# Edge passes of a graph network on one core: waits, leads and sources of the operands in the loop over groups

### What is the reference?

```python
# L0, three times: weighted sum over the edges of a node
m = f[src] * edge_w[:, None, None]
agg = jax.ops.segment_sum(m, dst, num_segments=n)
# L1: largest value over the edges of a node (by dst)
out = jax.ops.segment_max(e, dst, num_segments=x.shape[0])
# L3, three times: the same by src
agg = jax.ops.segment_max(e, src, num_segments=N)
```

### Which lines change?

The index of a gather is read from the array of all indices in SBUF, and the weight of an edge from `WE`; neither is loaded per group any more. The mask has a semaphore of its own, which VectorE waits for. GpSimd waits for `turned` of the group that used the slot before, in a loop written out in full. SyncE prefetches a mask once the scan of its slot is done, issues the store of group g + 1, and then waits for the landing of group g, with one semaphore for each half of `O`. TensorE's `forth` runs one group ahead instead of two, ScalarE's `scale` two instead of three.

```diff
--- before.py
+++ after.py
@@ -204,7 +204,6 @@
         place_hi, place_lo, pay_hi, pay_lo, oh_place, oh_pay, no_places, digit_tmp = carve(
             YBASE, *[((ET,), F32)] * 4, ((2, GT, ET), BF16), ((2, GT, 2, P), BF16), ((P + ET,), BF16), ((3, ET), I32))
         idxbuf = sb("idxbuf", [P, SETS, GT], I32)
-        wbuf = sb("wbuf", [P, SETS, GT])
         maskbuf = sb("maskbuf", [P, SETS, GT * P], BF16)
         ident = sb("ident", [P, P])
         iota_p = sb("iota_p", [P, 1])
@@ -1167,9 +1166,10 @@
             op0, op1 = ops
             with Stage(nc, name) as st:
                 got = gathered
-                ready = [st.sem(f"ready{q}") for q in range(SETS)]
-                names = ("scaled", "turned", "scanned", "back", "pairs", "o_free", "stored", "go_pool", "go_act", "go_sp")
-                scaled, turned, scanned, back, pairs, o_free, stored, go_pool, go_act, go_sp = (st.sem(n) for n in names)
+                mask_in = [st.sem(f"mask_in{q}") for q in range(SETS)]
+                stored = [st.sem(f"stored{b}") for b in range(2)]
+                names = ("scaled", "turned", "scanned", "back", "pairs", "o_free")
+                scaled, turned, scanned, back, pairs, o_free = (st.sem(n) for n in names)
                 fm = st.stack.enter_context(nc.psum_tensor(f"{name}_fm", [P, 2, 2, GT * P], F32))
                 em = st.stack.enter_context(nc.psum_tensor(f"{name}_em", [P, 2, 2, D], F32))
                 side = beside(st, name)
@@ -1179,45 +1179,38 @@
                     return side[engine](eng) if engine in side else ([], [])
 
                 out_rows = PR[0:EP, :].rearrange("(t p) d -> p t d", p=P)
-                uses = 3 if weighted else 2
                 block = st.block()
 
                 @block.sync
                 def _(eng):
-                    def prefetch(g, q):
-
-                        eng.dma_start(idxbuf[:, q, :], index[:, ds(g * GT, GT)]).then_inc(ready[q], 16)
-                        eng.dma_start(maskbuf[:, q, :], mask[0:1, ds(g * (GT * P), GT * P)].broadcast_to([P, GT * P])).then_inc(ready[q], 16)
-                        if weighted:
-                            eng.dma_start(wbuf[:, q, :], WE[:, ds(g * GT, GT)]).then_inc(ready[q], 16)
+                    def prefetch(g, q, turn):
+                        eng.wait_ge(scanned, g - SETS + 3)
+                        eng.dma_start(maskbuf[:, q, :], mask[0:1, ds(g * (GT * P), GT * P)].broadcast_to([P, GT * P])).then_inc(mask_in[q], 16)
+
+                    def store(g, q, turn):
+                        eng.wait_ge(pairs, g * 2 + 6)
+                        eng.dma_start(out_rows[:, ds(g * GT, GT), :], O[:, q % 2, :, 0:D]).then_inc(stored[q % 2], 16)
+
+                    def landed(g, q, turn):
+                        eng.wait_ge(stored[q % 2], turn * (SETS // 2 * 16) + (q // 2 * 16 + 16))
+                        eng.sem_inc(o_free, 1)
 
                     for q in range(SETS):
-                        prefetch(q, q)
-
-                    def store(g, q):
-                        eng.wait_ge(pairs, g * 2 + 6)
-                        eng.sem_inc(go_sp, 1)
-                        eng.dma_start(out_rows[:, ds(g * GT, GT), :], O[:, q % 2, :, 0:D]).then_inc(stored, 16)
-                        if not isinstance(g, int) or g + SETS < NG:
-                            prefetch(g + SETS, q)
-                        eng.wait_ge(stored, g * 16 + 16)
-                        eng.sem_inc(o_free, 1)
-
+                        eng.dma_start(maskbuf[:, q, :], mask[0:1, q * (GT * P):(q + 1) * (GT * P)].broadcast_to([P, GT * P])).then_inc(mask_in[q], 16)
                     early, late = beside_on("sync", eng)
-                    pipelined(NG, SETS, eng, *early, (lambda g, q, turn: store(g, q), 0), *late, flat=flat)
-                    if "sync_end" in side:
-                        side["sync_end"](eng)
+                    pipelined(NG, SETS, eng, *early, (lambda g, q, turn: None if isinstance(g, int) and g < SETS else prefetch(g, q, turn), SETS),
+                              (store, 1), (landed, 0), *late, flat=flat)
 
                 @block.gpsimd
                 def _(eng):
-                    def gather(g, q, turn):
-                        eng.wait_ge(ready[q], turn * (16 * uses) + 16 * uses)
-                        eng.sem_inc(go_pool, 1)
+                    for g in range(NG):
+                        q = g % SETS
+                        if g >= SETS:
+                            eng.wait_ge(turned, g - SETS + 1)
                         for k in range(GT):
+                            t = g * GT + k
                             eng.indirect_dma_start(G[:, q * GT + k, 0:D], None, T,
-                                                   bass.IndirectOffsetOnAxis(ap=idxbuf[:, q, k:k + 1], axis=0)).then_inc(got[q].sem, 16)
-
-                    pipelined(NG, SETS, eng, (gather, 0))
+                                                   bass.IndirectOffsetOnAxis(ap=index[:, t:t + 1], axis=0)).then_inc(got[q].sem, 16)
 
                 @block.tensor
                 def _(eng):
@@ -1243,7 +1236,7 @@
                             last.then_inc(back, 1)
 
                     early, late = beside_on("tensor", eng)
-                    pipelined(NG, SETS, eng, *early, (forth, 2), (hither, 0), *late, flat=flat)
+                    pipelined(NG, SETS, eng, *early, (forth, 1), (hither, 0), *late, flat=flat)
                     if "tensor_end" in side:
                         side["tensor_end"](eng)
 
@@ -1255,6 +1248,7 @@
                     eng.sem_inc(scanned, 1)
 
                     def scan(g, q, turn):
+                        eng.wait_ge(mask_in[q], turn * 16 + 16)
                         eng.wait_ge(turned, g + 1)
                         eng.wait_ge(pairs, g * 2 + 2)
                         eng.wait_ge(scanned, g + 2)
@@ -1276,7 +1270,8 @@
                     def scale(g, q, turn):
                         got[q].arrived(eng, turn * GT + GT)
                         for k in range(GT):
-                            last = eng.activation(G[:, q * GT + k, 0:D], G[:, q * GT + k, 0:D], ACT.Copy, scale=wbuf[:, q, k:k + 1])
+                            last = eng.activation(G[:, q * GT + k, 0:D], G[:, q * GT + k, 0:D], ACT.Copy,
+                                                  scale=WE[:, ds(g * GT + k, 1)])
                         last.then_inc(scaled, 1)
 
                     def evac(g, q, turn):
@@ -1286,7 +1281,7 @@
                             eng.activation(O[:, q % 2, 2 * pair:2 * pair + 2, 0:D], em[:, pair], ACT.Copy).then_inc(pairs, 1)
 
                     early, late = beside_on("scalar", eng)
-                    scaling = [(scale, 3)] if weighted else []
+                    scaling = [(scale, 2)] if weighted else []
                     pipelined(NG, SETS, eng, *early, *scaling, (evac, 0), *late, flat=flat)
             for q in range(SETS):
                 got[q].close(GT * ((NG - q + SETS - 1) // SETS))
```

### What does the profiler show before the change?

The page is one execution under the profiler, slowest core; times in us unless marked ns, Lnnn a source line. Parts: engine busy times, 40 slices in busy tenths (PEclk is TensorE's granted clock), DMA queues, the critical chain, the costliest instruction groups (busy, mean ns, idle before and its releaser), DMA issues. The chain is left out here.

```text
span 6921.8 us, 77457 instructions
## 1 busy us (share of the span) xinstructions
PE 3574.0 (52%) x17780; PEld 2926.9 (42%) x17780; DVE 3350.5 (48%) x7592; ACT 1790.9 (26%) x4041; POOL 3304.1 (48%) x3472
## 2 busy tenths in 40 slices
PE   5565555555555555655445552544454444644443
PEld 5554445554554443443323332443444344433342
DVE  6765444453554446666546666333343333433334
ACT  3444334442443331111222221211111111111111
POOL 4555355553555425544355553355534555245552
PEclk7666767777776777777666675656576666766665
DMA  4666456662665515555357773455534555245552
GB/s 121 189 184 190 119 160 176 173 179 90 178 178 164 161 43 147 161 150 148 105 145 204 204 211 88 124 161 163 164 100 133 164 169 164 85 140 164 166 164 77
DMA packets 968371, 1039.33 MB, mean 150 GB/s; under 512 B 303391, under 2 KB 846877, under 8 KB 968261
## 3 DMA queue, kind: packets, MB, share of 16 engines
q1 hardware_dynamic: 805076, 595.16, 29.3%
q0 software_dynamic: 163184, 442.91, 23.4%
HBM read 586.09 MB, written 449.35 MB: 150 GB/s over the span
## 5 line engine op out<-in xcount | busy, mean ns | idle before, releaser
L1217 POOL DMA_INDIRECT WORK<-table,idxbuf x2744 | 2598.8, 947 | 2785.5 <-DMA maskbuf<-low_src 929.2
L1262 DVE TENSOR_TENSOR_SCAN WORK<-maskbuf,WORK,e_fm 128x512 f32<-128x512 bf16 x1372 | 1679.0, 1265 | 1659.9 <-ACT WORK L1286 1270.5
L1232 PE MATMUL e_fm<-ident,WORK 128*128 128x128 f32 x5488 | 1149.2, 378 | 1665.0 <-DVE WORK L1262 648.1
L1232 PEld LDWEIGHTS e_fm<-ident,WORK 128*128 128x128 f32 x5488 | 948.4, 200 | 1823.4 <-issue 1269.8
L1286 ACT ACTIVATE WORK<-e_em 128x512 f32<-128x512 f32 x1372 | 784.2, 594 | 3256.3 <-remote 1468.9
L1241 PE MATMUL e_em<-ident,WORK 128*128 128x128 f32 x5488 | 1115.7, 367 | 812.6 <-ACT WORK L1286 481.2
L1241 PEld LDWEIGHTS e_em<-ident,WORK 128*128 128x128 f32 x5488 | 956.9, 197 | 886.3 <-ACT WORK L1286 487.8
L1279 ACT ACTIVATE WORK<-WORK,wbuf 128x256 f32<-128x256 f32 x1176 | 500.0, 498 | 482.7 <-DMA WORK<-table,idxbuf 443.2
L1614 POOL DMA_INDIRECT WORK<-table_attention,idxbuf x392 | 377.5, 963 | 291.2 <-DMA ARENA<-attention_masks 157.9
L854 DVE SCALAR_TENSOR_TENSOR ARENA<-e_rb,upto 128x128 bf16<-128x128 f32 x392 | 90.6, 287 | 695.7 <-remote 382.7
L1644 PE MATMUL att_o<-WORK 128*128 128x264 f32 x784 | 314.1, 569 | 0.0
(11 more groups left out here) (309 smaller groups left out, 4210.6 us busy)
## 6 DMA issues: line engine op xcount, KB each, us to landing
edge_results<-WORK SPq DMA_DIRECT2D x686, 512.0 KB
edge_results_attention<-WORK SPq DMA_DIRECT2D x98, 544.0 KB
WORK<-table,idxbuf POOLq DMA_INDIRECT x2744
maskbuf<-nst_dst SPq DMA_DIRECT2D x294, 128.0 KB
maskbuf<-low_src SPq DMA_DIRECT2D x294, 128.0 KB
ARENA<-dst_row SPq DMA_DIRECT2D x98, 256.0 KB
table<-ARENA SPq DMA_DIRECT2D x35, 640.0 KB, 3.2
maskbuf<-low_dst SPq DMA_DIRECT2D x98, 128.0 KB
```

The costliest lines, as they stand in the source:

```text
L1217: eng.indirect_dma_start(G[:, q * GT + k, 0:D], None, T, bass.IndirectOffsetOnAxis(ap=idxbuf[:, q, k:k + 1], axis=0)).then_inc(got[q].sem, 16)
L1232: last = eng.transpose(fm[:, q % 2, h, k * P:(k + 1) * P], G[:, q * GT + k, h * P:(h + 1) * P], ident[:, :])
L1262: last = eng.tensor_tensor_scan(S[:, q % 2, h, :], maskbuf[:, q, :], fm[:, q % 2, h, :], S[:, 1 - q % 2, h, GT * P - 1:GT * P], op0, op1)
```

### What were the times without the change?

| what | value |
| --- | --- |
| time, median of 2 runs | 6919.6 us |
| profiled execution: its time, its span | 6923.75 us, 6921.8 us |
| PE busy | 3574.0 us (52%) |
| DVE busy | 3350.5 us (48%) |
| POOL busy | 3304.1 us (48%) |
| ACT busy | 1790.9 us (26%) |
| DMA | 1039.33 MB, mean 150 GB/s |
| mean granted TensorE clock | 0.68 of full speed |

### Did it help?

The edit saved 9.3% of the run time.

The changed kernel took 6272.3 us (median of two runs, 6269.01 to 6275.58) against 6919.6 us: a ratio of 0.9072, interval 0.9050 to 0.9094. The profiled execution took 6275.58 us with a span of 6273.9 us.

| pass | beside it | before, us | after, us | less |
| --- | --- | --- | --- | --- |
| e0, weighted | counts and weights | 637.4 | 580.0 | 57.4 |
| e1, weighted | ranks | 704.6 | 679.9 | 24.7 |
| e2, weighted | ranks | 709.6 | 679.7 | 29.9 |
| e3 | order | 749.7 | 607.0 | 142.7 |
| e5 | nothing | 704.6 | 574.8 | 129.8 |

A forecast was written before the change was run, and what follows sets the result against it. The prediction took the store loop to bound the edge passes. Gains of 560 us (bare), 360 (weighted) and 80 (VectorE-heavy) made 1,000 off 6,919.6, reduced somewhat to give 5,980 us, 8 times in 10 between 5,700 and 6,400.

The forecast's parts named there:

- a pass is bound by stores: Edge passes: SyncE waits for each store's landing before issuing the next; about 7.1 us a group, 700 us a bare pass.
- Stores 5.3 us apart: SyncE's store loop: two stores went out 5.3 us apart, from which one landing was estimated at 5.5 us.
- the 15.9 us that ScalarE sat idle: Eviction by ScalarE: it once sat idle 15.9 us, read as waiting for a free output half.
- GpSimd starve on mask landings: Gathers: prefetches hang behind store landings, so GpSimd starves, 929 us idle before gathers in one kind of pass.
- GpSimd's issue, 5.0 us a group: Four gathers a group on GpSimd, issue included, take 5.0 us and become the limit after the change.
- bare passes at 5.2 us: Three passes with nothing beside them: about 5.2 us a group with starts, gaining 186 us each, 560 us together.
- The passes with edge weights: Three weighted passes, with more DMA and other work beside them: 5.9 us a group, gaining 120 us each, 360 us.
- The pass with the order work (e3): Pass with 502 us of VectorE work in its stage: can hardly go below 600 us, gaining 80 us.
- TensorE's lead of one: TensorE running one group ahead should be enough, since it can turn the next group under 2.5 us of scans.
- The way to the other side: Freely running gathers keep DMA engines from stores, landing after 13.6 us: 8.3 us a group, 7,730 us; slower 0.04.
- the 1,000 forecast: Sum of the gains over the seven edge passes: 560, 360 and 80 us, together 1,000 us off 6,919.6.
- The range: Whole kernel time: 8 times in 10 between 5,700 and 6,400 us, around 5,980 us.

The follow-up runs named there:

- e7: Not a run: an edge pass with nothing beside it; 699.9 us in the kernel before, 574.3 us in the changed kernel.
- e6: Not a run: an edge pass with nothing beside it; 693.8 us in the kernel before, 575.0 us in the changed kernel.

### Why the time fell by 647 us, and why the forecast came near it by the wrong road

The main cause of the outcome is the moment at which a gather may start. Before, GpSimd waited until a mask had landed whose load was issued behind the store of six groups earlier; after, it waits only until TensorE has turned (transposed) the group that used the slot. With this gate alone put back into the changed kernel (the mask's load behind the store again, the gather behind its landing) the time was 0.992 of the kernel before, where the whole change gives 0.907. The three passes with nothing beside them then took 645 to 663 us, where they took 569 to 579 in every kernel with gathers and the new gate.

The forecast said that a pass is bound by stores, one in flight, each waited for before the next is issued. This was the step that failed. Two stores in flight alone gave 0.998 (0.9957 to 1.0005); the change with one store in flight still gave 0.921, and a third output buffer left a bare pass at 569 us. The trace of before had the answer. A line of SyncE's waits over the whole of it, those for the landing of an edge pass's store:

```profile
SPq L1204 <- DMA edge_results<-WORK: 284.5, 237, 6.7
```

No such wait was longer than 6.7 us, and in the last three passes SyncE was past the landing 3.0 us after it had issued the store (median), never more than 7.2. The forecast had two misreadings here. Stores 5.3 us apart are not a landing of 5.3 us. And the 15.9 us that ScalarE sat idle in pass e7 (the last of the seven) were not a wait for a free output half: SyncE was past the landing of the last store, issued at 6178.27, by 6183.4, after 5.2 us and not 13.6, and both halves were free. ScalarE started at 6191.94, and TensorE's signal for the transposes back had gone up at 6191.92, 8.5 us after the records of these matmuls ended. In this pass ScalarE had 33 waits of over 5 us, 434 us in all, and 31 of them ended within 0.1 us of such a signal. Rows of the same stretch:

```profile
6181.85 1.54 PE L1241 MATMUL e_em<-ident,WORK 128*128 128x128 f32 x8
...
6196.32 0.40 SPq L1200 DMA_DIRECT2D edge_results<-WORK  x1
...
6197.58 0.62 SPq L1190 DMA_DIRECT2D maskbuf<-low_src  x1
...
6201.57 0.94 POOL L1217 DMA_INDIRECT WORK<-table,idxbuf  x1 [9.26 <-DMA maskbuf<-low_src]
```

The late signal held the eviction, the eviction the store, the store the mask's load behind it, and that the gathers. This is the loop that the new gate cuts. The forecast did see GpSimd starve on mask landings, but took that for an effect of the stores' landings and gave it no term of its own.

The forecast put GpSimd's issue, 5.0 us a group, as the next limit and bare passes at 5.2 us. They came to 5.9 us, so they gained 119 to 130 us each where 186 were forecast. The gathers do hold them, as plain loads of the same bytes in their place took a pass to 346 us, but by more than their issue. In the changed kernel's timeline of e7 TensorE's signals come late:

```profile
5843.20 1.91 PE L1234 MATMUL e_em<-ident,WORK 128*128 128x128 f32 x8
...
5844.91 1.12 PE L1225 MATMUL e_fm<-ident,WORK 128*128 128x128 f32 x8
...
5849.30 0.60 ACT L1281 ACTIVATE WORK<-e_em 128x512 f32<-128x512 f32 x1 [6.96 <-DMA maskbuf<-low_dst]
...
5853.53 0.60 ACT L1281 ACTIVATE WORK<-e_em 128x512 f32<-128x512 f32 x1 [3.64 <-issue]
...
5854.54 0.94 POOL L1212 DMA_INDIRECT WORK<-table,BYSRC  x1 [2.72 <-DMA edge_results<-WORK]
5854.56 2.45 DVE L1256 TENSOR_TENSOR_SCAN WORK<-maskbuf,WORK,e_fm 128x512 f32<-128x512 bf16 x2 [7.54 <-DMA edge_results<-WORK]
```

The turn recorded from 5844.91 to 5846.03 is what both the gather at 5854.54 and the scan at 5854.56 wait for, and its semaphore went up at 5854.28, 8.25 us after the record's end. The semaphore records of the trace tell how common this is. In this pass 146 of the 245 signals kept of the two transposing steps came over 1 us after their record ended; in a pass of 346 us with plain loads, 2 of 296. In e7 before the change they were 101 of 253, so the change did not bring them. The ring of gather slots is often full and waits for TensorE (91.7 us of the bare pass e6), which is the part of the 5.9 us that is not issue. The names that the waits carry (a mask, a store) belong to neither. How much of a bare pass the late signals cost and how much the gathers' issue was not separated by a run.

The passes with edge weights were put at 120 us less each, 360 together, on the thought that they were bare passes with more work; they gave 57.4, 24.7 and 29.9, 112 us. The first of them (e0, counts and weights beside it) did come to the forecast 5.9 us a group, but it had started at 6.5 and not at 7.1, so it had only 57 us to give. For the two with rank work beside them (e1 and e2) the term was sized without looking at what orders that work. VectorE's step `places` there waits for TensorE's rank matmuls and the next scan waits for `places`, about 14 us for two groups after the change, whatever the stores do; with `places` moved behind the scan these passes fell by 43 to 46 us each. The new gate gave little or nothing there: with the old gate and operands read in place they took 664 to 665 us, with the whole change 665 to 674 in the same batch.

The pass with the order work (e3) was put at 80 us less, as a floor of 600 us by VectorE's 502 us of work. It came to 607.0 us: the end was right, and a start of 749.7 us made it 142.7 us. That VectorE's work sets this end no run shows. The granted clock rose there as well, from 0.74 to 0.87 of full speed, and the same matmuls took 383.7 us for 425.8. That the forecast started this pass too low hid part of the shortfall elsewhere.

The forecast called TensorE's lead of one enough. It was more: with TensorE's and ScalarE's longer leads put back the passes with ranks took 894 us against some 670, while bare passes did not move (575.6 to 577.5 us). Twice 220 us hang on a term to which the forecast gave no price. These 220 us are no part of the 647: the kernel before had the longer leads too, with the old gate, and its passes with ranks took 705 to 710 us. The shorter leads keep the new gate from doing harm in these two passes. Reading in place alone gave 0.964 (0.960 to 0.969), bare passes of 638 to 661 us, also unpriced.

The way to the other side, stores that land 13.6 us late because gathers crowd them out, did not come: with a third buffer nothing changed, so the landing did not set the pace, and the 13.6 us were TensorE's late signal. In sum 629 us of passes stand against the 1,000 forecast. The range held the time by luck: it had room for bare passes near 5.9 us, and the mechanism behind it was wrong.

The shares of the parts do not add up. In place alone gives 3.6 per cent, a second store alone nothing, and taking the gate or the leads out of the finished change loses some 90 or 70 per cent of it. With the old gate, all else of the change together gave 0.992, less than reading in place alone, 0.964, so the shorter leads and the second store gain nothing there. The kernels with the new gate and the shorter leads measured 0.901 to 0.921, with and without the second store, a third buffer and the moved step; no other kernel with gathers was below 0.964.

### What carries over to other kernels?

In a ring of buffers, look at what the refill waits for, and follow it back to the step that truly frees the slot; here a wait for data that the refill does not use, loaded behind a store, held 209 us of one pass of 694. Depth of a lead is not slack: a step that runs two ahead but writes a double buffer waits for the very consumer of the current group, and everything behind it in the engine's order waits too. Before a stall is priced by the name that a wait carries, look at which of its semaphores went up last, and take that resource off the path in one small run. Here the first shows that the 15.9 us read as a store's were TensorE's signal, the second that stores did not set the pace.

### What did the runs show of the hardware that was not expected?

TensorE's signal came over 8 us after its record had ended while gathers by GpSimd were in flight: 8.25 us in the timeline of the changed kernel, 8.5 us in that of before, and over 1 us for 146 of 245 signals of a bare pass after the change, against 2 of 296 with plain loads. In the pass e1 with the longer leads put back VectorE stood 10.84 us for TensorE's rank matmuls; it started 6.0 us after their last record had ended, and GpSimd had issued seven gathers while it stood. The Trainium skill, Perfetto Trace Analysis, section Tensor Engine Instruction, says that the end of a matmul in the profile is estimated from its size, and that its semaphore goes up only when PSUM has acknowledged the writes; the gap of 8.25 us agrees with records that are not measured ends. What holds the signals is not shown.

The bytes alone do not do it: with plain loads the DMA engines ran full, at 329 GB/s against 199, and the signals were on time. The Trainium skill, SBUF — State Buffer, section SBUF: two separate sides, says that DMA traffic cannot slow a compute engine's access and that TensorE waits for no one there; the run with plain loads agrees. With gathers by GpSimd the measurement shows TensorE's signals late all the same, by a path that no run here tells.

The granted clock was 0.69 of full speed over a bare pass with gathers and 0.92 over one with plain loads, with the same matmuls and fewer gaps between them.
